# An adjacency-masked two-kernel graph layer with LayerNorm: x^T stored by pieces, no warm-up of TensorE, norms and variances on ScalarE, another order of the setup

### What does this kernel compute?

```python
# x + f(x, adj), then LayerNorm over the last axis
z_l, z_g, v = h @ W_lang.T, h @ W_grav.T, h @ W_V.T
zn  = z_l / max(norm(z_l), EPS)
A_l = max(zn @ zn.T, 0) * not_eye
d2  = max(sq + sq.T - 2 * z_g @ z_g.T, 0)          # sq: row sums of z_g * z_g
A_g = exp(-d2 / (2 * sigma * sigma)) * not_eye
K_l, K_g = (A * mask / max(rowsum(A * mask), EPS) for A in (A_l, A_g))
K   = w_l * K_l + (1 - w_l) * K_g                   # w_l = sigmoid(gate_logit)
y   = layernorm(h + (K @ v) @ W_O.T)                # eps 1e-5
```

### What was edited?

- The host lays x^T out piece by piece, so that each of the six transfers reads one contiguous block.
- The twelve transposes of the identity ahead of the first product are gone.
- VectorE reduces all six pieces of x before it makes the scale of W_lang; TensorE spreads x's maximum one pair of matmul groups earlier; the product of the two scales (`fraw`) is formed by ScalarE.
- In the first step of the second half's projection the fourth chunk, whose PSUM bank has to be drained first, comes behind the three others in all three passes; the spread of W_grav's maximum, and the reductions of W_grav, W_V and W_O, have other places.
- The scaling of the low rows by their norms (`low_l_norms`) goes from GpSimd to ScalarE.
- For rows 0 to 6 the LayerNorm's `bn_stats` and `bn_aggr` on VectorE are replaced by a row sum taken with the residual and a square with a sum on ScalarE; row 7 keeps them.

```diff
@@ -92,7 +91,7 @@
     top_after = {11: "vo"}
-    w_top_after = {8: (WV,), 9: (WO,)}
+    w_top_after = {7: (WO,)}
     scale_after = {11: ("vo", WV, WO + 1)}
     hi_after = {3: pieces_of[WG], 11: pieces_of[WV], 12: pieces_of[WO]}
...
@@ -469,7 +476,7 @@
                 if i == 0:
-                    pe.wait_ge(low_l_ready, 1)
+                    pe.wait_ge(low_l_diag_ready, 1)
                     pe.wait_ge(low_g_ready, 1)
                     pe.wait_ge(spread_read, 2 * HALVES)
                 else:
...
@@ -540,28 +547,30 @@
                             last.then_inc(proj_ready, 1)
                         if (d, c) == (DC - 2, 1):
                             spread_top("l")
-                        if (d, c) == (DC - 1, 1):
+                        if (d, c) == (DC - 2, 3):
                             spread_top("x")
             def left_second_half():
-                for d in range(DC):
-                    for n, (a, b) in enumerate(((HI, HI), (LO, HI), (HI, LO))):
-                        if b == HI:
-
-                            pe.wait_ge((w_hi, wl_lo)[a], d + 1)
-                        if a == HI:
-
-                            pe.wait_ge((x_hi, x_lo)[b][1], d + 1)
-                        for c in range(DC):
-                            if (d, n) == (0, 0) and RAW + c >= SETUP_BANKS:
-                                bank_free(RAW + c - SETUP_BANKS)
-                            last = nc.tensor.matmul(setup_bank(RAW + c), wl[:, a, d, c * P:(c + 1) * P],
-                                                    xs[:, b, d, halves[1]], start=(d == 0 and n == 0),
-                                                    stop=(d == DC - 1 and n == 2))
-                            if d == DC - 1 and n == 2:
-                                last.then_inc(proj_ready, 1)
-                        if (d, n) == (2, 0):
-                            spread_top("g")
+                pairs = ((HI, HI), (LO, HI), (HI, LO))
+
+                order = [(0, n, c) for chunks in (range(DC - 1), range(DC - 1, DC)) for n in range(3) for c in chunks]
+                order += [(d, n, c) for d in range(1, DC) for n in range(3) for c in range(DC)]
+                for d, n, c in order:
+                    a, b = pairs[n]
+                    if c == 0 and b == HI:
+
+                        pe.wait_ge((w_hi, wl_lo)[a], d + 1)
+                    if c == 0 and a == HI:
+
+                        pe.wait_ge((x_hi, x_lo)[b][1], d + 1)
+                    if (d, n) == (0, 0) and RAW + c >= SETUP_BANKS:
+                        bank_free(RAW + c - SETUP_BANKS)
+                    last = nc.tensor.matmul(setup_bank(RAW + c), wl[:, a, d, c * P:(c + 1) * P], xs[:, b, d, halves[1]],
+                                            start=(d == 0 and n == 0), stop=(d == DC - 1 and n == 2))
+                    if d == DC - 1 and n == 2:
+                        last.then_inc(proj_ready, 1)
+                    if (d, n, c) == (1, 2, DC - 1):
+                        spread_top("g")
             def z_job(n, k, c, h):
...
@@ -577,14 +586,14 @@
                 maxima = maxima_of[name]
                 pe.wait_ge(top_found, tops[name])
+                if name == "x":
+
+                    pe.wait_ge(scale_ready, scales["l"])
                 for column in range(maxima.shape[1]):
                     last = nc.tensor.transpose(top_ps(column), maxima[:, column:column + 1].broadcast_to([P, P]), ident[:])
                 last.then_inc(top_spread, 1)
             pe.wait_ge(ident_ready, 1)
-            for n in range(WARM_UP):
-                nc.tensor.transpose(row_ps[0][:, n % (BANK // P) * P:(n % (BANK // P) + 1) * P], ident[:], ident[:])
-
             left_first_half()
             left_second_half()
             for n, (what, job) in enumerate(setup_jobs):
...
@@ -632,8 +641,11 @@
         @block.scalar
         def _(act):
+
             for n, (h, c0, c1) in enumerate(x_pieces):
-                nc.scalar.dma_start(xT32[:, h, c0:c1, :], xT[h, :, c0:c1, :]).then_inc(x_loaded[n], DMA)
+                start = (h * DC + c0) * P * BANK
+                piece = xT[start:start + (c1 - c0) * P * BANK].rearrange("(p c n) -> p c n", p=P, c=c1 - c0)
+                nc.scalar.dma_start(xT32[:, h, c0:c1, :], piece).then_inc(x_loaded[n], DMA)
             def split_x(h, c):
...
@@ -661,6 +673,9 @@
             for n, (what, job) in enumerate(setup_jobs):
                 if n < RAW:
                     split_x(1, n)
+                if n == 0:
+                    nc.scalar.activation(fraw[:], sx[:], ACT.Identity, scale=wscale[:, WL:WL + 1]).then_inc(fraw_ready, 1)
+                    act.wait_ge(fraw_ready, 1)
                 if what == "wvo":
                     act.wait_ge(proj_ready, n + 1)
                     nc.scalar.copy(w32[WVO][:, job, :], setup_bank(n)).then_inc(proj_hi, 1)
...
@@ -699,6 +714,12 @@
                 part = e_row[:, i % 2, 0:(LAST - i) * P]
                 nc.scalar.activation(part, part, ACT.Exp, scale=bc[:, 3:4]).then_inc(exp_done, 1)
+            def low_l_norms(i):
+
+                act.wait_ge(gram_drained[L], i + 2)
+                row = low_row(L, i)
+                nc.scalar.activation(row, row, ACT.Identity, scale=rn[:, i:i + 1]).then_inc(low_l_ready, 1)
+
             def scale_exponent(i):
                 act.wait_ge(coef_ready, i + 1)
...
@@ -734,6 +755,14 @@
                 for columns, run in low_columns(L, i):
                     last = nc.scalar.copy(kt_part(i, HI, columns), run)
                 last.then_inc(low_hi, 1)
+
+            def variance(i):
+
+                act.wait_ge(out_drained, i + 1)
+                nc.scalar.activation(nmean[:, i:i + 1], row_sum[:, i:i + 1], ACT.Identity, scale=-1.0 / D).then_inc(nmean_ready, 1)
+                act.wait_ge(nmean_ready, i + 1)
+                nc.scalar.activation(squares_of[:], rows[:, i, :], ACT.Square, bias=nmean[:, i:i + 1],
+                                     accum_out=square_sum[:, i:i + 1]).then_inc(variance_ready, 1)
             def normalise(i):
...
@@ -748,7 +777,10 @@
             diagonal_exponents()
             v_hi(2)
             exponent(0)
+            act.wait_ge(rn_ready, 1)
             for i in range(NT):
+                if i < LAST:
+                    low_l_norms(i)
                 if i < LAST:
                     scale_exponent(i)
                 if i + 1 < LAST:
...
@@ -767,8 +799,12 @@
                     low_column(i - 1)
                 for r in normalise_in_row[i]:
                     normalise(r)
+                for r in residual_in_row[i]:
+                    variance(r)
             low_column(LAST)
             for r in rest(normalise_in_row)[:-1]:
+                if r + 1 < LAST:
+                    variance(r + 1)
                 normalise(r)
         @block.vector
...
@@ -854,26 +890,25 @@
                     x_top_piece(c)
             link(last)
             highest(wmax[:, WL:WL + 1], wpart[:, WL, :])
-            x_top_piece(DC - 1)
+            for n in range(DC - 1, DC + 2):
+                last = x_top_piece(n)
+            link(last)
+            highest(xmax[:], xpart[:])
             w_scale("l", WL, WL + 1)
-            x_top_piece(DC)
-            link(x_top_piece(DC + 1))
-            highest(xmax[:], xpart[:])
             shared_top("x", xtop[:])
-            link(scale_from(sx[:], xtop[:], xtmp[:]))
-            nc.vector.tensor_tensor(fraw[:], wscale[:, WL:WL + 1], sx[:], ALU.mult).then_inc(scale_ready, 1)
+            scale_from(sx[:], xtop[:], xtmp[:]).then_inc(scale_ready, 1)
             dve.wait_ge(scale_ready, scales["x"])
+            w_top_half(WG, 0)
             for n in range(RAW):
                 split_x(n)
                 z_lo(n, setup_jobs[n][1])
                 if n == 1:
-                    w_top_half(WG, 0)
-                if n == 2:
                     link(w_top_half(WG, 1))
                     highest(wmax[:, WG:WG + 1], wpart[:, WG % 3, 0:2])
             w_scale("g", WG, WG + 1)
             for piece in pieces_of[WG]:
                 split_w(piece)
+            w_top(WV)
             for n, (what, job) in enumerate(setup_jobs):
                 if n < RAW:
                     continue
...
@@ -1022,7 +1057,10 @@
             def scale_low(i):
-                dve.wait_ge(low_l_ready, i + 1)
+                if i == 0:
+                    dve.wait_ge(low_l_diag_ready, 1)
+                else:
+                    dve.wait_ge(low_l_ready, i)
                 dve.wait_ge(coef_b_ready, i + 1)
                 for t, run in low_columns(L, i):
                     factor = spread_ps[:, L * P:(L + 1) * P].unsqueeze(1).broadcast_to([P, t.stop - t.start, P])
...
@@ -1046,13 +1084,17 @@
                     dve.wait_ge(rows_loaded, DMA)
                 for n, (src, cols) in enumerate(parts):
                     dve.wait_ge(out_ready, i + n + 1)
+                    if i < LAST:
```

(63 more changed lines are left out.)

### What did one profiled run look like?

How to read it: one execution, slowest core, us unless ns; L and a number is a source line. 1 busy time by engine, 2 the same in 40 slices (tenths; PEclk the granted TensorE clock), 3 DMA queues, 4 the chain that set the end, 5 groups by cost and what they waited for, 6 DMA issues and landing times.

```text
span 194.9 us, 2800 instructions; the slowest of 8 cores (192.7 to 194.9 us)
## 1 busy us (share of the span) xinstructions
PE 179.5 (92%) x1050; PEld 98.0 (50%) x1050; DVE 148.1 (76%) x267; ACT 60.8 (31%) x100; POOL 97.2 (50%) x115
## 2 busy tenths in 40 slices
PE   5399969999999999999999999999999997998990
PEld 4144414443444479844665564545464653543570
DVE  0370789789793236999798989989999999969343
ACT  0200572781572214023205315151413133443310
POOL 1000795093000000035199958788685988898721
PEclk9999999999999999999999999999999999999999
DMA  6989989900000000000000221119911202011231
GB/s 83 275 291 227 229 348 370 309 25 0 2 0 3 0 0 3 0 3 2 0 0 3 47 47 37 25 22 167 330 29 27 44 13 67 14 54 59 76 140 54
DMA packets 13469, 16.69 MB, mean 86 GB/s; under 512 B 8336, under 2 KB 8592, under 8 KB 13328
## 3 DMA queue, kind: packets, MB, share of 16 engines
q1 hardware_dynamic: 11552, 12.32, 23.3%
q10 hardware_dynamic: 1904, 4.19, 7.1%
HBM read 12.58 MB, written 2.10 MB: 75 GB/s over the span
## 4 chain that ended last, share of the span: by engine, by line
PE 53%; DVE 30%; issue 6%; ACT 5%; DMA 4%; POOLq 0%; DVEq 0%; POOL 0%
PE banks L406 17%; PE banks L444 15%; PE banks L513 12%; PE banks L537 6%; DMA xT<-xT 4%; DVE wpart L791 3%; DVE k_row L1020 2%; DVE low_l L1029 2%; DVE xs L846 2%; ACT xs L641 1%; DVE zl L838 1%; DVE sq L926 1%; DVE xpart L791 1%; DVE wvo L830 1%; ACT wg L646 1%
## 5 line engine op out<-in xcount | busy, mean ns | idle before, releaser
L444 PE MATMUL banks<-zg 128*128 128x128 f16 (+3 forms) x216 | 25.0, 272 | 0.0
L444 PE MATMUL banks<-zl 128*128 128x128 f16 (+3 forms) x216 | 24.9, 272 | 0.0
L513 PE MATMUL banks<-vo,wg 128*128 128x512 f16 (+1 forms) x120 | 21.6, 336 | 0.7 <-issue 0.7
L513 PE MATMUL banks<-vo,wl 128*128 128x512 f16 x96 | 21.7, 379 | 0.5 <-DVE vo L936 0.5
L406 PE MATMUL banks<-wvo,xs 128*128 128x512 f16 x96 | 22.0, 379 | 0.1
L406 PE MATMUL banks<-xs,wg 128*128 128x512 f16 x96 | 21.0, 379 | 0.0
L1219 POOL TENSOR_TENSOR norm<-sq,half 128x8 f32<-128x8 f32 x1 | 1.7, 1667 | 38.6 <-DVE sq L926 38.6
L537 PE MATMUL banks<-xT,low_l 128*128 128x512 f32 x32 | 17.3, 698 | 3.4 <-DMA xT<-xT 3.4
L444 PEld LDWEIGHTS banks<-zl 128*128 128x128 f16 x216 | 16.3, 98 | 8.1
L444 PEld LDWEIGHTS banks<-zg 128*128 128x128 f16 x216 | 16.4, 100 | 7.2
L513 PEld LDWEIGHTS banks<-vo,wg 128*128 128x128 f16 x120 | 11.6, 98 | 9.2 <-issue 1.1
(11 more groups left out here) (146 smaller groups left out, 320.7 us busy)
## 6 DMA issues: line engine op xcount, KB each, us to landing
mask<-adj SPq DMA_DIRECT2D x1, 4096.0 KB, 23.0
xs<-x ACTq DMA_DIRECT2D x1, 2048.0 KB, 10.3
y<-xs SPq DMA_DIRECT2D x7, 256.0 KB, 2.1
low_l<-WlT SPq DMA_DIRECT2D x4, 256.0 KB, 8.5
xT<-xT ACTq DMA_DIRECT2D x4, 256.0 KB, 8.9
xT<-xT ACTq DMA_DIRECT2D x2, 512.0 KB, 10.3
low_l<-Wg_blocks SPq DMA_DIRECT2D x2, 512.0 KB, 4.4
low_l<-Wv SPq DMA_DIRECT2D x2, 512.0 KB, 9.8
```

The source lines that it names most:

```text
L444: last = nc.tensor.matmul(gram[k][:, place], z[k][:, l, c, tokens], z[k][:, r, c, others], start=(c == 0 and n == 0), stop=(c == DC - 1 an ...
L513: last = nc.tensor.matmul(out, left[:, a, j, :], vo[:, b, j, cols], start=(n == 0), stop=(n == len(passes) - 1))
```

### What were the times without the change?

| what | before |
|---|---|
| time, median of 3 runs | 197.12 us (196.13 to 197.55) |
| the profiled execution's own time | 196.61 us |
| its span on the slowest core | 194.9 us (the 8 cores: 192.7 to 194.9) |
| TensorE (PE) busy | 179.5 us, 92% of the span |
| VectorE (DVE) busy | 148.1 us, 76% |
| GpSimd (POOL) busy | 97.2 us, 50% |
| ScalarE (ACT) busy | 60.8 us, 31% |
| granted TensorE clock | 1.00 in each of the eight stretches |
| the twelve warm-up transposes | from 1.58 to 4.40 us |
| first product of the left projection | at 7.83 us |
| its products' weight loads follow each other | every 0.86 us until 13.94 us, every 0.43 us from then on |
| PE busy of 0 to 28 us | 21.08 us |
| PE busy of 28 to 128 us (100 us) | 99.29 us |
| PE busy of 128 to 164.3 us (36.3 us) | 34.45 us |
| PE busy of 164.3 to 190 us (25.7 us) | 24.68 us |

### What did the forecast say?

The prediction took TensorE to bound the kernel. Setup 2.7 us plus row steps 0.8 us made 3.5 us, from 197.1 to 193.6 us, with a range of 191.8 to 196.0 us.

### What happened to the run time?

Faster: a run takes 4.5% less time than it did.

The changed kernel takes 188.18 us (median of 4 runs, 187.66 to 188.45) against 197.3 us before (4 runs, 196.13 to 197.55). The ratio is 0.9546, 95% interval 0.9502 to 0.9590: 4.5% faster, about 9.0 us. All times and ratios here are of executions in which every core had a granted clock near 1; in some executions of these kernels the cores of a die showed about 0.85 and took some 20 to 30 us longer, and they are left out.

The account below looks back on a forecast made before the run.

Parts of the forecast that it names:

- 2.7 us in the setup: Setup: waits of 0.9, 1.3 and 0.7 us on TensorE close, 2.9 us in sum, of which 2.7 us were counted.
- 0.8 us in the row steps: Row steps: gain counted from moving statistics and norms, out of TensorE's 1.4 us of waiting for coefficients.
- Nor do I give the layout of x^T anything: Start of the kernel: storing x^T piece by piece was counted as worth nothing.
- three waits: Setup, TensorE: 0.9 us for x's maximum, 1.3 us for the split of x, 0.7 us for the fourth chunk's bank.
- the 0.9 us counted for x's maximum: Setup: reducing x's last pieces in VectorE's idle time takes away TensorE's 0.92 us wait for x's maximum.
- the 1.3 and 0.7 us counted: Setup: TensorE's waits for the split of x (1.3 us) and the fourth chunk's bank (0.7 us) should close.
- TensorE can regain only its wait for coefficients, 1.4 us in all: Row steps: VectorE saves about 1.7 us, but TensorE gains at most its 1.4 us coefficient wait; 0.8 us counted.
- the 1.7 us of VectorE counted for two rows: Row steps from step 4: without statistics and their small aggregate, two rows on the chain save VectorE about 1.7 us.
- the norms' loss: Row steps: norms queue on ScalarE ahead of the scaling VectorE waits for; no separate size, within the 0.8 us count.
- I give its removal nothing: Start of the kernel: the warm-up ended 3.4 us before the first product, so removing it was counted as worth nothing.
- The way to the other side: Without the warm-up, ten more float32 products come 0.86 us apart, not 0.43: 4.3 us lost, 197.9 us in all.

### Why was the prediction wrong?

The prediction said 193.6 us, from 2.7 us in the setup and 0.8 us in the row steps. The kernel takes 188.18 us against 197.3 us before. The sign and most of the mechanism of the setup were right; the layout of x^T, a term put at nothing, was worth as much as the setup, and the row steps were counted far too small.

The main cause of the 9 us is not one thing but three, of nearly equal size, each shown by itself. With x^T stored by pieces alone the kernel took 0.9885 of the time before, some 2.3 us less. With the new order of the setup alone it took 0.9877, some 2.4 us less. With the scaling of the low rows by their norms and the variances on ScalarE alone (the norms and the statistics below) it took 0.9860, some 2.8 us less. With the warm-up removed alone it took 0.9997. The three times add up to 7.5 us of the 9.0 us. Some 0.9 us of the rest is the longer tail that only the kernel with the order alone shows: there a load of instructions starts 4.1 to 4.6 us behind TensorE's end, and the last store lands in 2.7 to 3.0 us instead of 1.8 to 2.2 us; what is left, 0.6 us, is within the intervals of the four ratios.

- **"Nor do I give the layout of x^T anything": this step failed.** The trace of the kernel before shows TensorE waiting 3.4 us for x^T ahead of its first product, and that wait went into the sum as fixed. With the layout alone the first product starts at 5.00 us in the mean of the cores, not at 7.64 us, and that is the start of the changed kernel too (4.99 us). The first piece of x^T landed in 3.3 to 5.3 us instead of 5.9 to 7.8 us, and the median of the four small ones was 6.8 to 7.8 us instead of 8.2 to 10.2 us.
- **The setup, 2.7 us for three waits: the mechanism held, the total by some luck.** With the new order alone TensorE took 3.28 us less from its first product to the diagonals, of which 2.59 us lie where the three waits were. But the 0.9 us counted for x's maximum was idle time of the weight loads, and the matmuls lost only 0.3 us there; for the split x and the drained bank they lost 1.4 and 0.8 us, more than the 1.3 and 0.7 us counted. The other 0.69 us lie behind these waits, where the wait of 0.5 us for the maxima of W_V and W_O went too; the prediction did not count it.
- **"TensorE can regain only its wait for coefficients, 1.4 us in all", and of that 0.8 us: this step failed.** The row steps became 3.04 us shorter in the changed kernel and 3.05 us with their two moves alone. The forecast took one wait of TensorE, for the coefficients, for the whole. There were two more, of 0.7 us ahead of the last 72 products and of 0.5 us for the low part of v, and both closed, with 0.4 us that stands in no row of the waits.
- **The statistics against the norms.** The norms were counted as a small loss, since they queue on ScalarE ahead of the scaling that VectorE waits for. They were a gain: with them alone on ScalarE the row steps became 1.24 us shorter. Of this 0.66 us come from one row step, in which VectorE's masking of 128x512 had run beside GpSimd's addition: it fell from 1.95 us to 0.68 us, and the forming of K, now beside that addition, rose from 0.87 to 1.48 us. Moving the statistics as well brought the other 1.81 us: 0.95 us in the three steps behind, where it takes up a wait that the norms had brought, and 0.85 us behind those. That this is near the 1.7 us of VectorE counted for two rows is in part chance; the statistics were not moved without the norms.
- **The part of the norms' loss that is real lies elsewhere.** With the norms on ScalarE the longer forming of K puts the transposing transfer of row 3 behind the 2 MB load of x's rows, no longer ahead of it, and ScalarE's cast of k_row in step 4 waits for that transfer 2.0 to 4.2 us with the norms alone, where it was at most 0.6 us. There the three steps behind it lasted from 23.4 to 25.1 us with the length of the wait (24.9 us before). With the variances moved too they stay between 23.2 and 23.8 us under waits of 3.1 to 4.4 us: without the statistics VectorE has the slack to absorb most of it. The wait is still in the changed kernel, 2.3 to 4.7 us on its cores. That the order of the two transfers is the cause of the wait is argued: on two cores of kernels with the old order it was 2.4 and 2.8 us as well.
- **"I give its removal nothing": right.** With the warm-up removed alone the ratio is 0.9997; with it put back into the changed kernel the time is 188.47 us against 188.18 us, within the uncertainty of some 0.8%, which could hide 1 us. The way to the other side, ten more slow products, did not come about: without the warm-up alone there were 4.5 slow products on a core against 4.0, counted behind the first two. The Trainium skill (TensorE: Matmul & The Clock Gate, Part 1: The HAM clock gate) says that the number of slow matmuls at the start differs from run to run of one kernel; the traces show the like from core to core, with 3 to 6 on the cores of the kernel before and 3 to 5 on those of the changed one.

### What carries over to other kernels?

- A wait of the first product for its data is a term like any other. Look at how the source of a first transfer lies in memory before writing it off as fixed: with each piece in one contiguous block the start came 2.6 us earlier, and a neighbour's transfers came earlier too.
- When work leaves an engine that alternates with the bottleneck, add up all the waits of the bottleneck in that stretch, not the largest one. And compare the durations of the same instruction beside a busy and beside an idle GpSimd: here that was worth 0.66 us net, about as much as one removed instruction of 0.69 us, but only in the step in which TensorE waited.
- After a move look at the order in which transfers are issued. Here a small urgent one slipped behind a large load, and a wait of up to 4.7 us showed up one step later.
- An idle time ahead of a weight load is not yet one of the matmuls: take what they lost from their own start times, 0.3 us here where the load's row has 0.92 us.

### What did the runs show of the hardware that I had not expected?

- The four 256 KB pieces of x^T took 8.2 to 10.2 us to land (their median on each core) when each was read as rows of 2 KB every 8 KB, and 6.8 to 7.8 us as one block; the 512 KB pieces, read as rows of 4 KB every 8 KB before, took 8.9 to 11.7 us so, and 10.1 to 11.1 us as one block.
- A VectorE instruction of one shape, 128x512 float32, took 1.95 us in row step 3 of the kernel before, beside GpSimd's addition of 2.02 us, and 0.68 us in the changed kernel and with the norms alone on ScalarE, where that addition was over. The Trainium skill (SBUF — State Buffer, SBUF: two separate sides) says that VectorE, in an instruction with two inputs in SBUF, and a GpSimd instruction that reads SBUF lock a shared pair of ports and that the one that comes second waits. The traces agree: the masking reads two SBUF operands, and where it began 0.63 us into GpSimd's 2.02 us it ended 0.56 us behind them; where it began 0.16 us ahead of a GpSimd instruction, as with 128x896, it took 1.09 us in all these kernels.
- The transposing transfer of row 3 took 10.0 to 12.4 us to land on the cores of the changed kernel, where a 2 MB load had been issued 0.13 us ahead of it, and 7.0 to 9.6 us in the kernel before, where that load was issued 0.49 us behind it; the median of all transposing transfers is about 2.6 us in both. With the load behind, it took 11.5 and 11.9 us on two cores of other kernels.
- A packet of the instruction queue that starts while the last store is in flight goes with a landing of 2.7 to 3.0 us instead of 1.8 to 2.2 us, on all eight cores of the kernel with the new order alone. That the packet delays the store was not tried by itself.
- With the new layout alone the warm-up ended at 4.4 us and the first product started at 4.2 to 6.2 us; two of the eight cores, with 0.9 and 1.1 us between the two, had no slow product at all, and another, with 1.1 us too, had four behind the first two. On core 5 of the changed kernel with the warm-up put back, whose first product came at 7.06 us, TensorE began quick and then had four slow ones from 8.13 us on:

```profile
7.57 0.19 PEld L545 LDWEIGHTS banks<-xT,low_l 128*128 128x128 f32 x1 [0.24 <-issue]
8.13 0.33 PEld L545 LDWEIGHTS banks<-xT,low_l 128*128 128x128 f32 x1 [0.38 <-issue]
8.99 0.33 PEld L545 LDWEIGHTS banks<-xT,low_l 128*128 128x128 f32 x1 [0.52 <-issue]
...
11.41 0.19 PEld L545 LDWEIGHTS banks<-xT,low_l 128*128 128x128 f32 x1 [0.38 <-issue]
```
